# Normalised rows turned on TensorE as two 16-bit halves inside the next step's embedding, and copied by ScalarE alone

## The chip, the cores and the metric

One NeuronCore of a Trainium2 chip runs the whole kernel. The metric is the device time of one execution in microseconds (us), lower is better.

## What is computed

The reference embeds patches of x (4 x 64 x 512 x 64, float32), adds an attention that needs no softmax over tokens, and adds a mixture of experts. Cut to what matters:

```python
xf = rfft(patches, axis=-2, norm='ortho')          # patches of 16 steps, stride 8, 64 channels
h = concat([xf.real, xf.imag]) @ W.T               # 16384 rows of 256
# layer 0, on x = layernorm(h), per batch of 4096 rows
q, k, v = split(x @ W_qkv + b_qkv); q -= mean(q); k -= mean(k)
k2 = l2_normalize(k*k / (sum(k*k) + 1e-7), axis=rows)
q2 = l2_normalize(q*q / (sum(q*q) + 1e-7), axis=features)
h = h + (v + (q2 @ (k2.T @ v)) / 64) @ W_out + b_out
# experts, on y = layernorm(h): the best two of eight
h = h + y + sum over e of combine[:, e] * (gelu(y @ w1[e] + b1[e]) @ w2[e] + b2[e])
```

## The kernel before

The engines are TensorE (PE, matmuls), ScalarE (ACT), VectorE (DVE), GpSimd (POOL) and SyncE (SP). The 16384 rows are 128 tiles of 128 rows, 32 tiles to a batch. The program has three stages: steps with an embedding (s = 0 to 127), in which from s = 40 on the attention of tile u = s - 40 (`LEAD` = 40) runs as well; the last steps without an embedding (to s = 180); and the experts, 142 blocks of 256 rows. Every engine has its own queue, written out by hand in the loop over s, and waits on semaphores; what stands in a queue is done in that order.

Step s does for the first half of the model: `embed(s)` (L277 to L279 with `w_tok`), 24 matmuls into bank 0 in which each product is made of three (high x high, low x high, high x low); ScalarE's `keep_h(s)` (L770) copies the tile to `h_a`; VectorE's `h_stats(s)` (L1075) takes its mean and variance; every fourth step the variances become scales. Four steps later `normalise(t)`, t = s - 4, makes `xn32` (L742), its 16-bit high half `xn_hi` (L745), and VectorE the low half `xn_lo` (L1059). `turn(t)`, in the same step, turns `xn32` with two float32 transposes into a half of a bank (L486); `xnT_high` (ScalarE, L777) copies it as 16-bit numbers to `xnT`, and `xnT_low` (VectorE, L1080) subtracts that from the bank and writes the low half. One step later `keys(t)` multiplies `xnT` with `w_k` (L277 to L279, L498), `square_keys` (ScalarE, L784) squares them and sums them, `key_scale` (VectorE, L1086 and L1090) makes `k_scale`, and in the next step `keys_high` (L751), `fourth_keys` (L757), `k2_low` (L1064), POOL's `add_k4` (L1390) and TensorE's `add_kx` follow. `x_high` (L764) and `x_low` (L1069) split a piece of the input for the next chunk of four embeddings.

For the second half of the model, step s does `turn_2` (four 16-bit transposes, L566) with ScalarE's copy `keep_turned` into `xn2T` (L844), `product_1` (`w_vo`), `product_2` (`m_at`, which waits for `xn2T` of the same step, as both lie in bank 6), and `keys`; VectorE's `add_attention` (L1141, L1146, L1150); ScalarE's `normalise_2` (L833, L835, L838) and `q2_high` (L816). The steps with s%4 = 0 have the queries of four tiles on TensorE (12 matmuls with `w_q`), which wait for VectorE's `before` (`place`, L1190); those with s%4 = 1 the squares of the queries on ScalarE (L792, L802); s%4 = 2 the routing product; s%4 = 3 sums of norms, the choice of experts and its ranks, and the variances.

ScalarE's order in a step: `keys_high`, `normalise`, `fourth_keys`, `normalise_2`, `x_high`, `keep_h`, `xnT_high`, `keep_turned`, `q2_high`, the step's own of the four, `square_keys`. VectorE's: `add_attention`, `k2_low`, `xn_low`, `x_low`, `h_stats`, `xnT_low`, `xn2_low` (L1160), `q2_low` (L1112), the step's own, `key_scale`. TensorE's: `embed`, `turn`, `turn_2`, `add_kx`, `product_1`, `product_2`, `keys`, the step's own.

From t = 36 on `turn` writes the half of bank 1 beside the keys, so that `keys(t)` waits for both copies of tile t + 1, which was turned in the same step.

## Time and profile before

| | us |
|---|---|
| median of 3 runs (lowest to highest) | 1845.22 (1839.43 to 1847.42) |
| the profiled execution's own time | 1842.99 |
| its span, first to last instruction | 1840.7 |
| PE busy in the span | 1545.9 (84%) |
| DVE busy | 1144.7 (62%) |
| ACT busy | 1089.6 (59%) |
| POOL busy | 808.4 (44%) |

The span is what the trace's times count from. A busy share is a mean over stages with different limits: the embeddings take the first 984 us or so of the span, the steps without them follow up to about 1215 us, and then come the experts. In a row of the timeline the first number is the start in us, the second the duration, and a bracket tells how long the engine had been idle and whose result ended that; neighbours on one engine overlap in their records, so what an instruction costs its queue is the distance to the next start.

### The profile page before, as it was taken

The numbers are of one execution on the slowest core, as the hardware profiler recorded it, in microseconds if no ns is written. First come the engines' busy times: TensorE is split into PE (matmuls) and PEld (weight loads), VectorE is DVE, ScalarE is ACT, GpSimd is POOL, SyncE is SP. The second block draws the span as 40 slices with busy tenths as digits, with TensorE's granted clock in tenths as the row PEclk, the third lists the DMA queues.
The fourth block names the chain that finished last, engine by engine and source line by source line (L and its number), as shares of the span: only waits on it lengthen the run. The fifth ranks groups of instructions, "written<-read, shape, count | busy, mean of one in ns | idle before, by whom it ended". The sixth has DMA issues, their size and how long they took to land. (4 is left out here: it accounts for less than half of the span.)

```text
span 1840.7 us, 45216 instructions
## 1 busy us (share of the span) xinstructions
PE 1545.9 (84%) x13769; PEld 1331.7 (72%) x13769; DVE 1144.7 (62%) x3867; ACT 1089.6 (59%) x2756; POOL 808.4 (44%) x672
## 2 busy tenths in 40 slices
PE   7999999888989889989898747741999999899995
PEld 6899888777878778877777535530887777777774
DVE  5466676676776676766676677662655555555553
ACT  1577767777767777767777556640544444444442
POOL 0011111233333333333333323451788888788887
PEclk9999999999999999999998869975999999999998
DMA  3433322333433333433322353324788888788886
GB/s 97 119 89 90 91 77 85 100 113 108 123 100 111 112 119 105 123 94 118 110 89 82 113 158 101 122 101 152 133 142 143 136 145 139 129 140 141 141 145 93
DMA packets 175271, 212.99 MB, mean 116 GB/s; under 512 B 21440, under 2 KB 148544, under 8 KB 174912
## 3 DMA queue, kind: packets, MB, share of 16 engines
q1 hardware_dynamic: 121856, 139.03, 26.5%
q0 software_dynamic: 53184, 71.08, 22.9%
q8 instruction: 121, 1.98, 0.4%
q14 instruction: 110, 0.90, 0.2%
HBM read 100.68 MB, written 109.35 MB: 114 GB/s over the span
## 5 line engine op out<-in xcount | busy, mean ns | idle before, releaser
L1415 POOL DMA_INDIRECT out<-y_all,row_at x284 | 452.6, 1594 | 131.6 <-issue 51.0
L1390 POOL TENSOR_TENSOR k4acc<-k4acc,k 128x256 f32<-128x256 f32 x124 | 94.6, 763 | 636.9 <-ACT k L757 636.9
L1396 POOL DMA_INDIRECT xs_rows<-xrow,slot_u x256 | 259.4, 1013 | 168.1 <-DVE slot_u L1199 92.0
L277 PE MATMUL bank<-w_tok,x_hi 128*128 128x256 f32 x1024 | 304.6, 297 | 19.9 <-DVE m_at L1133 8.6
L278 PE MATMUL bank<-w_tok,x_lo 128*128 128x256 f32 x1024 | 291.3, 285 | 0.0
L279 PE MATMUL bank<-w_tok,x_hi 128*128 128x256 f32 x1024 | 291.3, 284 | 0.0
L858 ACT ACTIVATE g_all<-bank,col 128x256 f32<-128x256 f32 x284 | 119.1, 470 | 209.1 <-PE bank L279 209.1
L277 PEld LDWEIGHTS bank<-w_tok,x_hi 128*128 128x128 f32 x1024 | 197.5, 193 | 27.7 <-issue 20.7
L278 PEld LDWEIGHTS bank<-w_tok,x_lo 128*128 128x128 f32 x1024 | 198.0, 193 | 0.6
L279 PEld LDWEIGHTS bank<-w_tok,x_hi 128*128 128x128 f32 x1024 | 197.7, 193 | 0.0
L1069 DVE TENSOR_TENSOR x_lo<-x_raw,x_hi 128x576 fp32r<-128x576 f32 x124 | 100.9, 814 | 117.9 <-ACT x_hi L764 117.5
L277 PE MATMUL bank<-xT_all,w 128*128 128x256 f16 x568 | 156.3, 275 | 20.3 <-issue 19.1
L874 ACT ACTIVATE y_all<-bank,gate 128x256 f32<-128x256 f32 x284 | 119.0, 470 | 72.9 <-PE bank L662 72.9
L277 PE MATMUL bank<-w,g_hi_all 128*128 x568 | 154.8, 273 | 2.4 <-DVE g_lo_all L1289 2.4
L278 PE MATMUL bank<-xT_all,w 128*128 128x256 f16 x568 | 156.6, 276 | 0.0
L279 PE MATMUL bank<-xT_all,w 128*128 128x256 f16 x568 | 155.5, 274 | 0.0
L279 PE MATMUL bank<-w,g_hi_all 128*128 x568 | 154.8, 273 | 0.0
L278 PE MATMUL bank<-w,g_lo_all 128*128 x568 | 154.8, 273 | 0.0
L630 PE MATMUL bank<-ident,xg_all 128*128 128x128 f16 x1136 | 88.3, 221 | 68.2 <-DMA xg_all<-xs_rows 47.9
L630 PEld LDWEIGHTS bank<-ident,xg_all 128*128 128x128 f16 x1136 | 72.3, 99 | 83.1 <-issue 49.5
L1296 DVE TENSOR_SCALAR gate<-tanh_g 128x2 f32<-128x2 f32 x142 | 28.9, 204 | 154.3 <-DMA out<-y_all,row_at 151.8
L751 ACT ACTIVATE k_hi<-k,k_scale 128x256 f16<-128x256 f32 x128 | 65.2, 509 | 92.5 <-DVE k_scale L1090 92.5
(226 smaller groups left out, 4606.6 us busy)
## 6 DMA issues: line engine op xcount, KB each, us to landing
x_raw<-x_in SPq DMA_DIRECT2D x128, 288.0 KB, 3.3
xg_all<-xs_rows SPq DMA_DIRECT2D x142, 258.0 KB, 3.3
h_rows<-h_a SPq DMA_DIRECT2D x128, 128.0 KB, 1.8
h_b<-h_rows SPq DMA_DIRECT2D x128, 128.0 KB, 3.3
out<-h_b SPq DMA_DIRECT2D x128, 128.0 KB, 3.2
xs_rows<-xnT SPq DMA_DIRECT2D x18, 258.0 KB, 2.8
out<-y_all,row_at POOLq DMA_INDIRECT x284
xs_rows<-xrow,slot_u POOLq DMA_INDIRECT x256, 3.0
```

The source lines that it names most:

```text
L277: eng.matmul(o, hi, w_hi, start=first, stop=False, skip_group_check=free)
L278: eng.matmul(o, lo, w_hi, start=False, stop=False, skip_group_check=free)
L279: return eng.matmul(o, hi, w_lo, start=False, stop=last, skip_group_check=free)
L630: mm = pe.transpose(o[:, x * BLOCK + hh * P:x * BLOCK + hh * P + P], xg[n % UC][:, hh, x * P:x * P + P], ident16[:, :])
L751: act.activation(k2_hi[:, t % 2, :], k2[:, t % 2, :], ACT.Copy, scale=k_scale[:, t % 2:t % 2 + 1])\
L858: ins = act.activation(g32[n % UC][:, f * BLOCK:f * BLOCK + BLOCK], half(1 + n % 2, f), ACT.Gelu, scale=1.0 / WS, bias=col_1[:, ds(e, 1), ...
L874: ins = act.activation(y[n % YR][:, hh * D:hh * D + D], half(3, hh), ACT.Copy, scale=gate[:, n % YR, hh:hh + 1])
L1069: dve.tensor_tensor(x_lo[:, c % 2, q * XQ:(q + 1) * XQ], x_raw[:, q, :], x_hi[:, c % 2, q * XQ:(q + 1) * XQ].bitcast(F32), ALU.subtract).t ...
L1296: dve.tensor_scalar(gate[:, r, :], tanh_g[:, r, :], (-0.5 if second(n) else 0.5) / WS, 0.5 / WS, ALU.mult, ALU.add)
L1390: pool.tensor_tensor(k4acc[:, p, :], k4acc[:, p, :], k4[:, t % 2, :], ALU.add).then_inc(k4_added, 1)
L1396: pool.indirect_dma_start(xs_rows[x], bass.IndirectOffsetOnAxis(slot_u[:, t // 4 % 2, t % 4, x:x + 1], 0), xrow[:, t % RING, :].bitcast(F3 ...
L1415: pool.indirect_dma_start(out, bass.IndirectOffsetOnAxis(row_at[:, r, hh:hh + 1], 0), y[r][:, hh * D:hh * D + D], None, compute_op=ALU.add)\
```

## The change

`turn` reads the two 16-bit halves `xn_hi` and `xn_lo` in place of `xn32`: four 16-bit transposes into the same half of bank 1 for every tile, in place of two float32 ones. It is called for tile s - 5, one step later than before, from within `embed(s)`, after the twelfth of its 24 matmuls (the last five tiles are turned behind the embeddings). ScalarE copies all four pieces, high and low, with one instruction (`keep_xnT`, 512 columns) in place of `xnT_high`'s 256, and it does so ahead of `normalise_2`, for tile s - 5. VectorE's `xnT_low` is gone. `keys(t)` waits for that one copy of its own tile. `normalise` no longer waits for the turn of two tiles back, but of four.

```diff
+            def turn(t):
+                pe.wait_ge(xn_hi_made, t + 1)
+                pe.wait_ge(xn_lo_made, t + 1)
+                if t >= 1:
+                    pe.wait_ge(k2_made, t)
+                o = half(1, 0).bitcast(F16)
+                for x, rows in enumerate((xn_hi, xn_lo)):
+                    for d in range(DC):
+                        mm = pe.transpose(o[:, (2 * x + d) * P:(2 * x + d) * P + P], rows[:, t % 4, d * P:d * P + P],
+                                          ident16[:, :])
+                mm.then_inc(xn_turned, 1)
...
                     mm = three(pe, o, hi, lo, w_tok[:, 0, k, :], w_tok[:, 1, k, :], k == 0, k == KC - 1)
+                    if k == KC // 2 - 1 and g >= 5:
+                        turn(g - 5)
                 mm.then_inc(h_made, 1)
...
             def keys(t):
-                ahead = t + 2 if ALONE <= t + 1 < ALL else t + 1
-                pe.wait_ge(xnT_hi_made, ahead)
-                pe.wait_ge(xnT_lo_made, ahead)
+                pe.wait_ge(xnT_made, t + 1)
...
-                if 0 <= s - 4 < ALL:
-                    turn(s - 4)
+                if ALL <= s < ALL + 5:
+                    turn(s - 5)
...
                 if t >= 2:
-                    act.wait_ge(xn_turned, t - 1)
                     act.wait_ge(xn_lo_made, t - 1)
                 if t >= 4:
                     act.wait_ge(kx_added, t - 3)
+                    act.wait_ge(xn_turned, t - 3)
...
-            def xnT_high(t):
+            def keep_xnT(t):
                 act.wait_ge(xn_turned, t + 1)
                 if t >= LEAD:
                     act.wait_ge(p1_made, t - LEAD + 1)
                 at = t % LEAD * P
-                act.activation(xnT[:, 0, :, at:at + P], turn_at(t).rearrange("p (c t) -> p c t", c=DC), ACT.Copy)\
-                   .then_inc(xnT_hi_made, 1)
+                act.activation(xnT[:, :, :, at:at + P],
+                               half(1, 0).bitcast(F16).rearrange("p (x c t) -> p x c t", x=2, c=DC), ACT.Copy)\
+                   .then_inc(xnT_made, 1)
...
                     fourth_keys(s - 6)
+                if 0 <= s - 5 < ALL:
+                    keep_xnT(s - 5)
                 if 0 <= u - 5 < ALL:
                     normalise_2(u - 5)
...
                     keep_h(s)
-                if 0 <= s - 4 < ALL:
-                    xnT_high(s - 4)
...
-            def xnT_low(t):
-                dve.wait_ge(xnT_hi_made, t + 1)
-                at = t % LEAD * P
-                dve.tensor_tensor(xnT[:, 1, :, at:at + P], turn_at(t).rearrange("p (c t) -> p c t", c=DC),
-                                  xnT[:, 0, :, at:at + P], ALU.subtract).then_inc(xnT_lo_made, 1)
```

How it moves the queues is shown at three places. First, ScalarE's queue in a step with both halves of the model (s%4 = 1). Before (L757 is `fourth_keys`, L833 to L838 `normalise_2`, L764 `x_high`, L770 `keep_h`, L777 `xnT_high`, L844 `keep_turned`, L816 `q2_high`):

```order
L757 ACTIVATE k<-k,k_scale 128x256 [waits k4_added]
L833 ACTIVATE xn_32<-h_b,norm_by,rstd 128x256 [waits rows_stored0,rstd2_made,xn2_lo_made]
L835 ACTIVATE h_b<-h_b,norm_by 128x256
L838 ACTIVATE xrow<-xn_32 128x256 [waits xn2_made]
L764 ACTIVATE x_hi<-x_raw 128x576 [waits h_made,x_in1]
L770 ACTIVATE h_a<-bank 128x256 [waits h_spilled1,h_made]
L777 ACTIVATE xnT<-bank 128x2x128 [waits p1_made,xn_turned]
L844 ACTIVATE xn2T<-bank 128x512 [waits logits_made,xn2_turned]
L816 ACTIVATE q_hi<-q 128x256 [waits p2_made,q2_made]
```

Now, with the line numbers of the changed kernel (L749 `fourth_keys`, L769 the new copy, L826 `normalise_2`, L756 `x_high`, L762 `keep_h`, L837 `keep_turned`):

```order
L749 ACTIVATE k<-k,k_scale 128x256 [waits k4_added]
L769 ACTIVATE xnT<-bank 128x4x128 [waits p1_made,xn_turned]
L826 ACTIVATE xn_32<-h_b,norm_by,rstd 128x256 [waits rows_stored0,rstd2_made,xn2_lo_made]
L828 ACTIVATE h_b<-h_b,norm_by 128x256
L831 ACTIVATE xrow<-xn_32 128x256 [waits xn2_made]
L756 ACTIVATE x_hi<-x_raw 128x576 [waits h_made,x_in1]
L762 ACTIVATE h_a<-bank 128x256 [waits h_spilled1,h_made]
L837 ACTIVATE xn2T<-bank 128x512 [waits logits_made,xn2_turned]
L809 ACTIVATE q_hi<-q 128x256 [waits p2_made,q2_made]
```

The copy has grown from two to four pieces of 128 columns and stands five places earlier, ahead of `normalise_2` and `x_high`. The second place is TensorE's queue at the end of an embedding before:

```order
L277 MATMUL bank0<-w_tok,x_hi 128x256
L278 MATMUL bank0<-w_tok,x_lo 128x256
L279 MATMUL bank0<-w_tok,x_hi 128x256
L486 MATMUL bank1<-ident,xn32 128x128 x2
L566 MATMUL bank6<-ident16,xrow 128x128 x4
L277 MATMUL bank2<-xn_hi,k2_hi 128x257
L278 MATMUL bank2<-xn_hi,k2_lo 128x257
```

and in the middle of one now (the end of it has `turn_2` directly behind the last L279):

```order
L278 MATMUL bank0<-w_tok,x_lo 128x256
L279 MATMUL bank0<-w_tok,x_hi 128x256
L461 MATMUL bank1<-ident16,xn_hi 128x128 x2
L461 MATMUL bank1<-ident16,xn_lo 128x128 x2
L277 MATMUL bank0<-w_tok,x_hi 128x256
L278 MATMUL bank0<-w_tok,x_lo 128x256
```

The transposes stand between the twelfth and the thirteenth matmul of the embedding and read the two 16-bit halves. The third place is VectorE's queue behind `x_low` in a step with s%4 = 0, before (L1080 is `xnT_low`, L1160 `xn2_low`):

```order
L1069 TENSOR_TENSOR x_lo<-x_raw,x_hi 128x576
L1075 BN_STATS st<-h_a 128x6
L1080 TENSOR_TENSOR xnT<-bank,xnT 128x2x128
L1160 TENSOR_TENSOR xrow<-xn_32,xrow 128x256
L1112 TENSOR_TENSOR q_lo<-q,q_hi 128x256
```

and now:

```order
L1062 TENSOR_TENSOR x_lo<-x_raw,x_hi 128x576
L1068 BN_STATS st<-h_a 128x6
L1147 TENSOR_TENSOR xrow<-xn_32,xrow 128x256
L1099 TENSOR_TENSOR q_lo<-q,q_hi 128x256
L1141 TENSOR_SCALAR q_guard<-q_n 128x4
```

One instruction of the queue is gone, and nothing else moved.

## Rows read from the trace of the kernel before

**Rows 1.** The page's first line: span and instructions.

```profile
span 1840.7 us, 45216 instructions
```

**Rows 2.** Windows, 300 to 1020 us: length, busy us of each engine, granted clock, DMA.

```profile
300.00:1020.00 720.00, 641.34 (x5672) 563.48 (x5671) 492.53 (x1872) 529.27 (x1315) 225.96 (x242) 0.99 0.36 106
```

**Rows 3.** Waits, 300 to 1020 us: us in total, times, longest us.

```profile
DVE x_lo L1069 <- ACT x_hi L764: 90.2, 74, 1.8
...
ACT k_hi L751 <- DVE k_scale L1090: 64.7, 79, 1.6
...
PE bank L277 <- ACT xn2T L844: 29.9, 38, 1.2
ACT h_a L770 <- PE bank L279: 24.7, 22, 4.1
```

**Rows 4.** Timeline of ACT, step s = 84 (s%4 = 0).

```profile
612.10 0.51 ACT L751 ACTIVATE k_hi<-k,k_scale 128x256 f16<-128x256 f32 x1 [0.82 <-DVE k_scale L1090]
...
614.00 0.59 ACT L833 ACTIVATE xn<-h_b,norm_by,rstd 128x256 f32<-128x256 f32 x1
...
615.86 0.36 ACT L770 ACTIVATE h_a<-bank 128x256 f32<-128x256 f32 x1
616.12 0.36 ACT L777 ACTIVATE xnT<-bank 128x256 f16<-128x256 f32 x1
616.39 0.58 ACT L844 ACTIVATE xn2T<-bank 128x512 f16<-128x512 f16 x1
616.87 0.41 ACT L816 ACTIVATE q_hi<-q 128x256 fp32r<-128x256 f32 x1
```

**Rows 5.** Timeline of DVE, the same step, from `x_low` to `place`.

```profile
615.99 0.76 DVE L1069 TENSOR_TENSOR x_lo<-x_raw,x_hi 128x576 fp32r<-128x576 f32 x1 [0.34 <-ACT x_hi L764]
...
617.00 0.41 DVE L1080 TENSOR_TENSOR xnT<-bank,xnT 128x256 f16<-128x256 f32 x1
617.33 0.41 DVE L1160 TENSOR_TENSOR xrow<-xn,xrow 128x256 f16<-128x256 f32 x1
...
619.54 0.17 DVE L1190 TENSOR_TENSOR before<-before,chunk_sel 128x16 f16<-128x16 f16 x1
```

**Rows 6.** Timeline of PE: embedding of s = 84, its queries, embedding of s = 85.

```profile
611.97 0.36 PE L277 MATMUL bank<-w_tok,x_hi 128*128 128x256 f32 x1
...
619.87 0.38 PE L277 MATMUL bank<-xnT,w_q 128*128 128x512 f16 x1 [1.03 <-DVE before L1190]
...
622.27 0.47 PE L277 MATMUL bank<-w_tok,x_hi 128*128 128x256 f32 x1
...
625.32 0.38 PE L486 MATMUL bank<-ident,xn 128*128 128x128 f32 x2
625.54 0.39 PE L566 MATMUL bank<-ident,xrow 128*128 128x128 f16 x4
625.76 0.27 PE L277 MATMUL bank<-xn_hi,k_hi 128*128 128x257 f16 x1
```

**Rows 7.** Timeline of ACT, step s = 85 (s%4 = 1).

```profile
622.72 0.59 ACT L833 ACTIVATE xn<-h_b,norm_by,rstd 128x256 f32<-128x256 f32 x1
...
625.52 0.38 ACT L770 ACTIVATE h_a<-bank 128x256 f32<-128x256 f32 x1 [0.85 <-PE bank L279]
...
626.07 0.60 ACT L844 ACTIVATE xn2T<-bank 128x512 f16<-128x512 f16 x1
```

**Rows 8.** Groups of `x_low`, 60 to 245 us, then 300 to 1020 us: busy, mean ns, idle before.

```profile
L1069 DVE TENSOR_TENSOR x_lo<-x_raw,x_hi 128x576 fp32r<-128x576 f32 x37 | 34.5, 932 | 18.9 <-ACT x_hi L764 18.6
...
L1069 DVE TENSOR_TENSOR x_lo<-x_raw,x_hi 128x576 fp32r<-128x576 f32 x76 | 57.6, 758 | 90.2 <-ACT x_hi L764 90.2
```

**Rows 9.** Group of `turn_2`'s transposes, 300 to 1020 us: busy, mean ns, idle before.

```profile
L566 PE MATMUL bank<-ident,xrow 128*128 128x128 f16 x336 | 32.7, 220 | 0.0
```

**Rows 10.** Timeline of ACT: `keep_h` of steps 83 and 87.

```profile
607.30 0.37 ACT L770 ACTIVATE h_a<-bank 128x256 f32<-128x256 f32 x1
...
641.47 0.36 ACT L770 ACTIVATE h_a<-bank 128x256 f32<-128x256 f32 x1
```

More of the change, by code:

```diff
@@ L232, in build @@
         xn_made, xn_hi_made, xn_lo_made = sem("xn_made"), sem("xn_hi_made"), sem("xn_lo_made")
-        xn_turned, xnT_hi_made, xnT_lo_made = sem("xn_turned"), sem("xnT_hi_made"), sem("xnT_lo_made")
+        xn_turned, xnT_made = sem("xn_turned"), sem("xnT_made")
         k_made, k2_made, k_scaled = sem("k_made"), sem("k2_made"), sem("k_scaled")
@@ L298, in chain_at @@
             return (b, k) if s >= TILES and b < B else (None, None)
-        ALONE = LEAD - 4
-        def turn_at(t):
-            return half(7 if t < ALONE else 1, 0)
         def row_tile(t):
@@ L475, in embed @@
                     mm = three(pe, o, hi, lo, w_tok[:, 0, k, :], w_tok[:, 1, k, :], k == 0, k == KC - 1)
+                    if k == KC // 2 - 1 and g >= 5:
+                        turn(g - 5)
                 mm.then_inc(h_made, 1)
-            def turn(t):
-                pe.wait_ge(xn_made, t + 1)
-                if 1 <= t < ALONE:
-                    pe.wait_ge(xnT_hi_made, t)
-                    pe.wait_ge(xnT_lo_made, t)
-                if t >= ALONE:
-                    pe.wait_ge(k2_made, t - 1)
-                for d in range(DC):
-                    mm = pe.transpose(turn_at(t)[:, d * P:d * P + P], xn32[:, t % 2, d * P:d * P + P], ident[:, :])
-                mm.then_inc(xn_turned, 1)
             def keys(t):
-                ahead = t + 2 if ALONE <= t + 1 < ALL else t + 1
-                pe.wait_ge(xnT_hi_made, ahead)
-                pe.wait_ge(xnT_lo_made, ahead)
+                pe.wait_ge(xnT_made, t + 1)
                 if t >= 1:
@@ L548, in product_1 @@
             def product_1(u):
-                if u == 0:
-                    pe.wait_ge(xnT_hi_made, ALONE)
-                    pe.wait_ge(xnT_lo_made, ALONE)
                 if u >= 1:
@@ L1332, in _ @@
                     h_stats(s)
-                if 0 <= s - 4 < ALL:
-                    xnT_low(s - 4)
                 if s % 4 == 3 and s < ALL:
```

## The prediction

> **What bounds the kernel now.** I read the page first, for its span alone [rows 1]: the profiled execution took 1843.0 us, 2.3 us more than this span, and the median of the runs, 1845.2 us, lies 2.2 us above it. The change touches only the steps with an embedding, the first two of three stages, so the second view is the windows [rows 2]. The reader is to see that no engine is full in 300 to 1020 us, where most of these steps lie: TensorE is busy for 641 of 720 us, at its full clock (0.99 granted), ScalarE for 529, VectorE for 493. The bound is then a ring of waits, and the third view shows it [rows 3]. VectorE waits for `x_hi` of ScalarE in 74 steps. ScalarE waits for VectorE's `k_scale` in 79. TensorE waits for `xn2T` of ScalarE in 38, and ScalarE waits for TensorE's embedding, before `keep_h`, only in 22. The steps come in groups of four, and these counts sort them (84 steps lie in the window, 21 groups):
>
> - From `k_hi` to the copy `xn2T`, ScalarE runs without a gap in three of the four steps (the second half of one: [rows 4]). TensorE waits for that copy, up to 1.2 us at a time [rows 3] and longest in the step with s%4 = 2, computes the second product and the keys, and ScalarE squares them: a ring of ScalarE and TensorE.
> - In steps with s%4 = 3 and 0, VectorE closes the ring: after `x_hi` it goes from `x_lo` through its queue to `before` or to `k_scale` without a stop longer than 0.3 us (first rows of that queue and its end [rows 5]), and in the step with s%4 = 0 TensorE's queries wait 1.03 us for `before` [rows 6].
> - Only in the step with s%4 = 1, whose embedding starts behind those queries, does ScalarE have slack: 0.85 us ahead of `keep_h` [rows 7].
>
> **The change, part by part.** All ScalarE prices are from start to start, since neighbours overlap.
>
> *The copy on ScalarE.* The old copy of 128x256 float32 takes 0.27 us of the queue (616.39 - 616.12 [rows 4]). The new one reads 512 16-bit columns of PSUM and writes 512. Its nearest row is L844, 512 16-bit columns in and out: 616.87 - 616.39 = 0.48 us [rows 4]. Its form differs only in that the output lies in four pieces of 128. Lower end 0.27, if bytes counted and not columns (512 halves fill the PSUM bytes of 256 floats); upper end 0.58, L844's whole duration [rows 4], if the four pieces cost it its overlap. I take 0.48. On this the Trainium skill speaks against the change: "ScalarE: Activation LUTs", What ACT_TABLE_LOAD costs, says that a copy pays per element, 16-bit and 32-bit alike, some 0.83 ns each over a fixed 186 ns, and that neighbours overlap by 93 ns. By that the copy would cost an estimated 0.52 us and the sum below would be 3 us more (84 steps x 0.04). The two rows agree with the per-element half of it: 256 more columns cost 0.21 us more.
>
> *Where it stands.* It moves from behind `keep_h` to ahead of `normalise_2`, so it now delays `x_hi` by 0.48 us, while `xn2T` gains back the 0.27.
>
> *VectorE* loses `xnT_low`: 617.33 - 617.00 = 0.33 us of its queue [rows 5].
>
> *TensorE.* Two float32 transposes leave (625.54 - 625.32 = 0.22 us) and four 16-bit ones come, which cost 625.76 - 625.54 = 0.22 us as `turn_2` shows [rows 6]: no difference in work, but they now lie inside the embedding, so `h_made` comes 0.22 us later and the wait for the transposes is met half-way. TensorE no longer waits for a `normalise` of the same step. SP's and POOL's queues keep their order; every transfer is asked for some 0.3 us later in its step and has a step or more in hand.
>
> Now the groups of four, each shift against the step before:
>
> 1. s%4 = 3 to 0: through `x_hi`, `x_lo` and VectorE's queue, +0.48 - 0.33 = +0.15 us.
> 2. s%4 = 0 to `before`, the queries and the next embedding: +0.15 us again. The copy waits for nothing here, if narrowly: this step's embedding starts at 611.97 [rows 6] and its tile is turned some 1.9 us later (as in item 3, with an embedding 0.1 us shorter, 611.97 to 614.93), at 613.9, while ScalarE comes to the copy at 614.00, where `normalise_2` starts now [rows 4].
> 3. s%4 = 1: **a new wait**. The embedding starts at 622.27 [rows 6]; twelve of its 24 matmuls, the four transposes and their way to ScalarE end 2.03 us later, at 624.30: 1.61 for the first half (the whole takes 3.05, to 625.32, and the matmuls behind the first start every 0.12 us, so the second half takes 1.44), 0.38 for the transposes, about the span of `turn_2`'s [rows 6], and 0.04 to the start on ScalarE. ScalarE would come to the copy at 622.72, where `normalise_2` starts now [rows 7]. It waits 1.6 us instead of the 0.85 later, and behind it in ScalarE's queue stand the copy 0.48, `normalise_2` and `x_high` 1.86 (614.00 to 615.86) and `keep_h` 0.26 [rows 4]: `xn2T` starts 2.03 + 2.60 = 4.63 us after the embedding's start, where it starts 3.80 after it today (626.07 - 622.27): +0.83 us. The squares of the queries and the keys follow it directly.
> 4. s%4 = 2 to 3: the ScalarE ring, +0.48 - 0.27 = +0.21 us.
>
> A group becomes 0.15 + 0.15 + 0.83 + 0.21 = 1.34 us longer; with 21 groups that is 28.1 us. At the three batch starts the embedding also starts late, and a wait as in item 3 takes the place of item 1's shift: 3 x 0.68 = 2.0 us. In the first stage (some 32 steps without attention) the ring of x_lo, h_stats, k_scale and ScalarE is as long as TensorE's work. It gains 0.48 - 0.33 = 0.15 us a step, but `x_lo` takes 932 ns there beside POOL's addition and 758 ns in the next stage, where it comes later behind that addition [rows 8], and the new copy pushes them apart. So -0.02 to +0.15 us a step, -1 to +5 us in all; I take 2, since the step with the variances has both the longer way to `x_hi` and the late `keep_h`. In the stage without embeddings only the last five copies remain, and the experts behind it wait for neither copy nor transposes: nothing there.
>
> Sum: 28.1 + 2.0 + 2 = 32.1 us; 1843.0 + 32.1 = 1875.1 us against the profiled execution, and **1877.3 us** for the median. A measurement of this kernel tells about 0.5% (9 us) from no change.
>
> **The rivals.**
>
> *No new wait.* If the embedding of s%4 = 1 starts early enough, item 3 shrinks to -0.27 + 0.22 = -0.05, and the group to 0.46 us: 9.7 + 2 = 12 us, so 1857. For it: the step leaves ScalarE slack, and the first two groups lack the wait for `before`. Against it: 2.03 us is long against that slack. 0.13.
>
> *A dearer or cheaper copy.* The group is 4 x copy - 0.58. At 0.58 it is 1.74: 36.5 + 5 = 41.5 us, 1887. At 0.27 it is 0.50: 10.5 + 2 = 12.5 us, 1858. 0.07 for near the upper end, 0.04 for near the lower.
>
> *The copy hides, and its savings show (faster).* Place: ScalarE's wait for `k_scale` ahead of `k_hi`, 64.7 us in 79 steps [rows 3]. If VectorE's queue came to its end at the same time whatever `x_hi` does, ScalarE would pay the copy out of that wait, and VectorE's 0.33 would count twice a group, ScalarE's 0.27 and item 3's 0.05 once: -0.98 us, -21 us, 1824. It decides from the point where the copy costs less than 0.33 us, or where `x_lo` does not wait for `x_hi`. Against it: `x_lo` waits for `x_hi` 90.2 us in 74 of the steps [rows 3]. 0.08.
>
> *Dear transposes.* If the four cost their mean duration of 0.22 us each in a row [rows 9] and not the 0.055 between starts, item 3 becomes +1.5 us: 21 x 0.66 = 14 us more, 1891. The Trainium skill has such a rule ("TensorE: Matmul & The Clock Gate", Part 4): a 16-bit transpose of this size costs about 275 ns in a kernel, which would make it 1896. The four of `turn_2`, 0.22 us for all behind one another at a clock of 0.99, speak against it here. 0.03.
>
> That the change does not do what it says is excluded by the order: 128 VectorE instructions fewer, 256 transposes more.
>
> **How the numbers follow.** The forecast, with a copy of 0.45 to 0.52 us and the first stage at its bounds, has 0.61 and gives 1871 to 1884; 0.04 is left for no visible change by something that I don't see. Slower by over 0.5% (above 1854.5): 0.61 + 0.13 + 0.07 + 0.04 + 0.03, less 0.04 for what of the second and of the cheap copy falls below, 0.84. Faster (below 1836): 0.08. Between: 0.08. The range takes in the second case, the cheap copy and the dear one and leaves out the faster case and the dear transposes: 1855 to 1887 us.
>
> **What the profile would show.** Right: ScalarE's new copy at about 590 ns, 128 times; in steps with s%4 = 1 a wait of 1.4 to 1.7 us ahead of it for the transposes, 20 or so times; the wait ahead of `keep_h` gone there; `keep_h` every 35.5 us per group where it is 34.2 now (607.30 to 641.47, the same step one group on [rows 10]); TensorE's wait for `xn2T` longer by 0.2 us in the step with s%4 = 2. Wrong: groups of 34.2 us or less; ScalarE waiting ahead of `k_hi` as much less as the copy costs; or the wait ahead of the copy absent.

## The result and the profile after

The changed kernel takes 1879.73 us (median of 4 runs, 1878.37 to 1881.83), the kernel before 1846.32 (4 runs): a ratio of 1.019, 95% interval 1.016 to 1.022. The forecast was 1877.3 us, 32.1 us more than before; the medians differ by 33.4 us, the two profiled executions (1842.99 and 1879.72 us) by 36.7. The first lines of the page, profiled execution:

```profile
span 1877.5 us, 45597 instructions
...
PE 1570.4 (84%) x14025; PEld 1343.8 (72%) x14025; DVE 1096.1 (58%) x3739; ACT 1117.9 (60%) x2756; POOL 819.9 (44%) x672
```

The span is 36.8 us longer than before [rows 1]. VectorE has 49 us less work and ScalarE 28 us more, and neither is full. Waits from 300 to 1060 us of the span (84 steps or a few more, as in [rows 3]):

```profile
DVE x_lo L1062 <- ACT x_hi L756: 164.9, 77, 3.8
...
ACT k_hi L743 <- DVE k_scale L1077: 61.8, 80, 1.6
PE bank L277 <- ACT xn2T L837: 48.8, 79, 1.4
ACT xnT L769 <- PE bank L461: 40.2, 25, 4.9
```

Three things have moved against [rows 3]. VectorE's wait for `x_hi` went from 90 to 165 us: in each step it has one subtraction less to do, and `x_hi` comes behind the copy. TensorE's wait for `xn2T` comes in 79 steps instead of 38. And `ACT h_a <- PE bank`, 24.7 us before, is gone; in its place stands a new wait of the copy for the transposes, 40 us. The step with s%4 = 1 (s = 85) on ScalarE, the counterpart of [rows 7]:

```profile
644.15 0.60 ACT L769 ACTIVATE xnT<-bank 128x512 f16<-128x512 f16 x1 [1.51 <-PE bank L461]
644.65 0.59 ACT L826 ACTIVATE xn<-h_b,norm_by,rstd 128x256 f32<-128x256 f32 x1
...
646.51 0.36 ACT L762 ACTIVATE h_a<-bank 128x256 f32<-128x256 f32 x1
646.78 0.59 ACT L837 ACTIVATE xn2T<-bank 128x512 f16<-128x512 f16 x1
```

and its embedding on TensorE, the counterpart of the last rows of [rows 6]:

```profile
642.10 0.47 PE L277 MATMUL bank<-w_tok,x_hi 128*128 128x256 f32 x1
...
643.60 0.28 PE L279 MATMUL bank<-w_tok,x_hi 128*128 128x256 f32 x1
643.72 0.28 PE L461 MATMUL bank<-ident,xn_hi 128*128 128x128 f16 x2
643.84 0.28 PE L461 MATMUL bank<-ident,xn_lo 128*128 128x128 f16 x2
643.92 0.36 PE L277 MATMUL bank<-w_tok,x_hi 128*128 128x256 f32 x1
644.12 0.28 PE L278 MATMUL bank<-w_tok,x_lo 128*128 128x256 f32 x1
...
645.44 0.40 PE L558 MATMUL bank<-ident,xrow 128*128 128x128 f16 x4
```

The copy starts 2.05 us after the embedding's start and waits 1.51 us for that; `xn2T` starts 4.68 us after it, where it did 3.80 before. The transposes take 0.20 us from start to start, and the first float32 product behind them another 0.20 where one inside a row of them takes 0.12 (643.60 to 643.72).

**The map of the ring.** The most useful view of this kernel is the distance from one `k_hi` (the first work of ScalarE's step) to the next, sorted by s%4. The two ends of it for the step with s%4 = 3:

```profile
623.53 0.51 ACT L743 ACTIVATE k_hi<-k,k_scale 128x256 f16<-128x256 f32 x1 [0.46 <-DVE k_scale L1077]
...
625.29 0.58 ACT L769 ACTIVATE xnT<-bank 128x512 f16<-128x512 f16 x1
625.77 0.59 ACT L826 ACTIVATE xn<-h_b,norm_by,rstd 128x256 f32<-128x256 f32 x1
...
632.08 0.51 ACT L743 ACTIVATE k_hi<-k,k_scale 128x256 f16<-128x256 f32 x1 [0.74 <-DVE k_scale L1077]
```

Here 8.55 us, where it is 8.42 in the kernel before; the copy itself costs the queue 0.48. The same distance, taken from the starts of all these rows in each trace: the main stage as the mean of 11 groups (of the 17 with s = 52 to 116, without the three around each of the two batch starts), the first stage as the mean of 6 (s = 12 to 32).

| kernel | main: 0→1 | 1→2 | 2→3 | 3→0 | group | first: 0→1 | 1→2 | 2→3 | 3→0 | group |
|---|---|---|---|---|---|---|---|---|---|---|
| before | 8.65 | 9.33 | 7.57 | 8.42 | 33.97 | 4.53 | 4.45 | 4.45 | 5.68 | 19.1 |
| changed | 8.66 | 10.22 | 7.77 | 8.62 | 35.28 | 4.56 | 4.70 | 4.60 | 5.64 | 19.5 |
| e1_turn_first | 8.67 | 9.37 | 7.77 | 8.62 | 34.43 | 5.04 | 5.05 | 5.05 | 5.64 | 20.8 |
| e2_copy_back | 8.35 | 9.86 | 7.77 | 8.15 | 34.13 | 5.34 | 5.14 | 5.15 | 5.35 | 21.0 |
| m1_between | 8.38 | 9.37 | 7.78 | 8.34 | 33.86 | 5.06 | 4.87 | 4.87 | 5.36 | 20.2 |
| m2_last_main | 8.35 | 9.85 | 7.29 | 8.15 | 33.64 | as changed | | | | 19.5 |
| m3_turn_first_main | 8.67 | 9.37 | 7.77 | 8.62 | 34.44 | as changed | | | | 19.5 |
| m5_dve_copies | 8.35 | 9.40 | 7.29 | 8.28 | 33.32 | as m1 | | | | 20.2 |
| n1_by_step | 8.35 | 9.37 | 7.30 | 8.15 | 33.16 | as changed | | | | 19.5 |
| n2_first_stage | 8.45 | 9.37 | 7.30 | 8.14 | 33.26 | 4.74 | 4.60 | 4.57 | 5.83 | 19.7 |
| n3_late_turn | 8.41 | 9.08 | 7.30 | 8.15 | 32.94 | as changed | | | | 19.5 |
| p1_first_of_step | 8.34 | 9.08 | 7.30 | 8.14 | 32.87 | 4.26 | 4.26 | 4.55 | 5.35 | 18.4 |

Most intervals repeat to 0.02 us within a kernel. The main exception is 0→1. In the kernel before it is 8.26 or 8.27 us in the two groups of the eleven in which VectorE does not stop, and 8.51 to 8.88 us in the others, where it stops once or twice for 0.2 to 0.4 us ahead of small instructions, without waiting for anything that the profile shows ("issue"). The changed kernel's 3→0 varies too: 8.55 us in most groups, up to 8.87 in the others.

### The profile page after: what moved, and what is told of

Read it like the earlier page. It is cut to its first block and busy times, and to the rows that moved or that the text cites. A ratio compares the mean times of both kernels' runs of the same rounds, so it can differ in the third digit from the quotient of the medians.

```text
span 1877.5 us, 45597 instructions
## 1 busy us (share of the span) xinstructions
PE 1570.4 (84%) x14025; PEld 1343.8 (72%) x14025; DVE 1096.1 (58%) x3739; ACT 1117.9 (60%) x2756; POOL 819.9 (44%) x672
## 5 line engine op out<-in xcount | busy, mean ns | idle before, releaser
L1381 POOL DMA_INDIRECT xs_rows<-xrow,slot_u x256 | 271.3, 1060 | 168.1 <-DVE slot_u L1186 91.0
L277 PE MATMUL bank<-w_tok,x_hi 128*128 128x256 f32 x1024 | 315.4, 308 | 19.8 <-DVE m_at L1120 8.6
L279 PE MATMUL bank<-w_tok,x_hi 128*128 128x256 f32 x1024 | 291.1, 284 | 0.0
L1062 DVE TENSOR_TENSOR x_lo<-x_raw,x_hi 128x576 fp32r<-128x576 f32 x124 | 94.8, 765 | 220.1 <-ACT x_hi L756 219.8
L279 PEld LDWEIGHTS bank<-w_tok,x_hi 128*128 128x128 f32 x1024 | 197.9, 193 | 0.0
L279 PE MATMUL bank<-xT_all,w 128*128 128x256 f16 x568 | 156.3, 275 | 0.0
L279 PE MATMUL bank<-w,g_hi_all 128*128 x568 | 154.8, 273 | 0.0
L277 PE MATMUL bank<-m_at,q_hi 128*128 128x256 f32 x256 | 86.6, 338 | 51.6 <-ACT xn2T L837 51.5
```

Source lines behind the costliest of these rows:

```text
L277: eng.matmul(o, hi, w_hi, start=first, stop=False, skip_group_check=free)
L279: return eng.matmul(o, hi, w_lo, start=False, stop=last, skip_group_check=free)
L1062: dve.tensor_tensor(x_lo[:, c % 2, q * XQ:(q + 1) * XQ], x_raw[:, q, :], x_hi[:, c % 2, q * XQ:(q + 1) * XQ].bitcast(F32), ALU.subtract).t ...
L1381: pool.indirect_dma_start(xs_rows[x], bass.IndirectOffsetOnAxis(slot_u[:, t // 4 % 2, t % 4, x:x + 1], 0), xrow[:, t % RING, :].bitcast(F3 ...
```

## The experiments

Each expectation speaks of the changed kernel unless it says otherwise. The kernels of one block ran beside the same runs of the kernel before.

### First block: one part at a time (kernel before 1845.43 us)

**e1_turn_first.** The transposes behind the first product of the embedding, not the twelfth.

```diff
-                    if k == KC // 2 - 1 and g >= 5:
+                    if k == 0 and g >= 5:
```

> The changed kernel, its four transposes behind the first three matmuls of the embedding and not behind the twelfth. If the forecast's item 3 is right (the wait of ScalarE's copy for the transposes is what costs 0.9 us of each group of four steps), the wait falls from 1.5 us to about 0.5, keep_h waits for the embedding again, and a group loses 0.9 us: 21 x 0.9 = 19 us less than the change, about 1861, 0.8% above the kernel before. Rival (the whole 1.37 us comes from the copy's longer work and its place ahead of x_high, the wait is paid by the slack behind it): no difference from the change, 1.8% above before.

Measured: 1870.23 us, ratio 1.014 (1.012 to 1.016). In the main stage 1→2 fell from 10.22 to 9.37 and nothing else moved, 0.85 us a group, as expected: the wait for the transposes is what the step with s%4 = 1 pays, and all of it. The total missed (1861 was expected), since the first stage became 1.3 us a group slower. TensorE stands still there for ScalarE's squares, since the transposes write the bank of the keys (10.3 us in 22 steps, 100 to 215 us). One of them:

```profile
184.93 0.27 PE L461 MATMUL bank<-ident,xn_hi 128*128 128x128 f16 x2 [0.90 <-ACT k L777]
```

**e2_copy_back.** The copy where `xnT_high` stood, behind `keep_h`.

```diff
-                if 0 <= s - 5 < ALL:
-                    keep_xnT(s - 5)
...
                     keep_h(s)
+                if 0 <= s - 5 < ALL:
+                    keep_xnT(s - 5)
```

> The changed kernel with its one change of ScalarE's order undone: the 512-column copy stands behind keep_h, where the narrow one stood; transposes stay inside the embedding. My theory: x_hi is no longer delayed, so the two steps that VectorE closes gain its 0.33 us each against the kernel before, the step with s%4 = 1 has +0.42 and s%4 = 2 has +0.21, a group -0.03 us: within 3 us of the kernel before. Rival (the wider copy or the transposes inside the embedding cost wherever they stand): 15 us or more above the kernel before.

Measured: 1868.66 us, ratio 1.013 (1.011 to 1.015). In the main stage 0→1 and 3→0 are 0.30 and 0.27 us shorter than before (VectorE's 0.33), 1→2 is 0.53 longer, 2→3 0.20: a group of 34.13, 0.16 over before. The total missed again, by the first stage (21.0 us a group). `keys` waits there for a copy of the same step, which waits for everything ahead of it on ScalarE:

```profile
180.07 0.28 PE L277 MATMUL bank<-w_k,xnT 128*128 128x256 f16 x1 [0.37 <-ACT xnT L769]
...
185.22 0.28 PE L277 MATMUL bank<-w_k,xnT 128*128 128x256 f16 x1 [0.38 <-ACT xnT L769]
```

The two starts are 5.15 us apart, which is the length of that ring: keys, `square_keys`, `k_scale`, `k_hi` and all of ScalarE's step to the copy, keys.

**e4_dve_extra.** VectorE does an added subtraction of 128x256 into a buffer that nobody reads, where `xnT_low` stood; its result is used for nothing.

```diff
...
                 dve.bn_stats(st[:, g % 4, :], h_a[:, g % HA, :])
+                if g >= 4:
+                    dve.wait_ge(idle_made, g - 4)
+                    dve.tensor_tensor(idle[:, :], xn32[:, g % 2, :], h_a[:, g % HA, :], ALU.subtract).then_inc(idle_made, 1)
```

> The changed kernel with a VectorE subtraction of 128x256 into an unused tile where xnT_low stood (some 0.42 us, 0.33 from start to start); it adds no result. If VectorE's queue closes two of four steps, a group gets 0.66 us longer, 14 us, and the first stage up to 7: 1894 to 1901, 2.6% to 3.0% above before. Rival (VectorE's queue is not on the path, removing xnT_low was worth nothing): as the change, 1.8% above.

Measured: 1910.86 us, ratio 1.035 (1.032 to 1.038). By step: 1→2 and 2→3 unchanged (10.19, 7.78), 3→0 from 8.55 in the undisturbed groups to 8.90 in all of them, +0.35, the price of the instruction. So VectorE closes the ring in that step and not in the other two. 0→1 rose by more than the expected 0.33: mean 9.57, single ones from 8.80 to 10.45, and with it the total missed its range. Two things lie on top of the instruction's price there. One is VectorE's own stops. In the group of 8.80 there is none, and it stands 0.34 above the same group of the changed kernel (8.46); in the group of 10.45 there are two (waits, 424 to 434 us):

```profile
DVE r_q L1148 <- issue: 0.4, 1, 0.4
DVE slot_u L1191 <- issue: 0.3, 1, 0.3
```

The other is TensorE's granted clock. In seven of the eleven groups, the one of 10.45 among them, it is 0.50 (1.2 GHz) for 3 us or so in the embedding of this step, which follows a wait of TensorE of 1.02 us in all eleven. The embedding's first 3.6 us in the group of 8.80 and in that of 10.45 (21 matmuls where there were 36):

```profile
386.28:389.90 3.62, 3.62 (x36) 3.50 (x36) 3.12 (x12) 3.56 (x8) 1.26 (x2) 1.00 0.01 2
422.17:425.80 3.63, 3.63 (x21) 3.54 (x21) 3.10 (x12) 2.59 (x6) 1.27 (x2) 0.53 0.03 6
```

The transposes come late with it, in six of the seven groups so late that the copy waits for them, which it does in none of the four at full clock:

```profile
425.14 0.60 ACT L771 ACTIVATE xnT<-bank 128x512 f16<-128x512 f16 x1 [0.98 <-PE bank L463]
```

0.7 us of stops and 0.98 of that wait are the 1.65 us between the two groups, to 0.03. So in 0→1 only the steps at full clock show what VectorE's instruction costs: 8.80 us without a stop, 9.36 to 9.42 in the three with two.

**e5_copy_twice.** ScalarE copies the same pieces a first time into a buffer that nobody reads.

```diff
+                act.wait_ge(idle_made, t)
+                act.activation(idle[:, :], half(1, 0).bitcast(F16), ACT.Copy).then_inc(idle_made, 1)
                 act.activation(xnT[:, :, :, at:at + P],
```

> The changed kernel with the 512-column copy done twice, first into an unused tile; it adds no result. By the forecast's sum a group is 4 x copy longer, so another 0.48 us adds 1.92 us a group, 40 us, and about 12 in the first stage: 1932, 4.6% above before. Rival (only the ring of ScalarE pays the copy, VectorE's steps don't): two of four steps, 20 us and 6: 1906, 3.2% above.

Measured: 1939.3 us, ratio 1.052 (1.050 to 1.054). 0→1, 1→2 and 3→0 are 0.52, 0.48 and 0.49 us longer, and so is 2→3 in seven of the 11 groups (8.26); in the other four it is 1.6 to 1.9 us longer. The four are those in which TensorE's granted clock falls to half, behind a wait for `xn2T` that is as long in the others (1.92 us; 1.99 in one of the four). The stretch behind that wait, in one of the seven and in one of the four (the last three numbers are granted clock and DMA):

```profile
421.02:424.00 2.98, 2.98 (x44) 2.86 (x45) 2.13 (x7) 1.44 (x5) 0.00 (x0) 1.00 0.84 236
458.19:461.80 3.61, 3.61 (x38) 3.09 (x39) 1.53 (x5) 1.15 (x4) 0.00 (x0) 0.53 0.75 224
```

The keys, and behind them `k_scale` and `k_hi`, come that much later. A copy ahead of `x_high` costs its whole 0.48 us in every one of the four steps, none of it hides; the steps at half clock are why the total passes the expected 1932 us. The first stage is 1.4 us a group slower, some 10 us up to s = 40, where 12 were expected.

### Second block: place and engine of the copy (kernel before 1844.25 us)

**m1_between.** The copy between `x_high` and `keep_h` in all steps.

```diff
-                if 0 <= s - 5 < ALL:
-                    keep_xnT(s - 5)
...
                     x_high(s // 4 + 1, s % 4)
+                if 0 <= s - 5 < ALL:
+                    keep_xnT(s - 5)
                 if s < ALL:
                     keep_h(s)
```

> The changed kernel with ScalarE's copy moved from ahead of normalise_2 to between x_high and keep_h, in every step; the transposes stay inside the embedding. My account (a price counts only where the copy stands ahead of what the next engine waits for): x_high is no longer behind the copy, so the steps 3 to 0 and 0 to 1 gain VectorE's 0.33 us each against the kernel before; in the step with s%4 = 1 the copy fits into ScalarE's wait for the embedding (-0.05, the transposes inside the embedding +0.22 against the old copy's -0.27); 2 to 3 stays at +0.21. Group 34.0 - 0.50 = 33.5 us, 21 groups -10.5 us; the first stage, where the copy is done before keep_h and keys wait for nothing, at the kernel before's 19.0 us a group or 0.3 less. Total 1845.4 - 10.5 - 1 = 1834 us (1828 to 1840). Rival (the copy costs its 0.48 us wherever it stands in ScalarE's queue, as the queue is the bound): group 35.2 or so, 1870 to 1880. Second rival: the transposes inside the embedding are what costs; then this kernel is no better than 1870 either.

Measured: 1851.44 us, ratio 1.004 (1.002 to 1.005), so 28 us faster than the changed kernel by the place of one instruction. 1→2 returns to 9.37, 0→1 falls to 8.38. 3→0 is 8.34 and not 8.09: the copy still holds up `keep_h` and what follows it (8.15 in e2 and m2, where it stands behind `keep_h`). The first stage is slower again, by 1.1 us a group against before, with the ring of e2 less the length of `keep_h` (the weight loads of keys, which read `xnT`, wait for the copy in 22 steps of 100 to 215 us, 12.5 us in all). I had written that nothing waits there, and that was wrong.

**m2_last_main.** From step 45 on the copy behind `keep_turned`, before that as in the change.

```diff
-                if 0 <= s - 5 < ALL:
+                if 0 <= s - 5 < ALL and s < LEAD + 5:
                     keep_xnT(s - 5)
...
                     keep_turned(u - 6)
+                if 0 <= s - 5 < ALL and s >= LEAD + 5:
+                    keep_xnT(s - 5)
```

> The changed kernel with the copy behind keep_turned from step 45 on, and as in the change before that. Main stage by my account, against the kernel before: VectorE's 0.33 us gained in the steps 3 to 0 and 0 to 1, in s%4 = 1 the copy now stands ahead of the squares (+0.22 - 0.27 + 0.48 = +0.43), 2 to 3 -0.27 since xn2T no longer stands behind a copy. Group 34.0 - 0.50 = 33.5 us, 21 groups -10.5 us. First stage and first batch start as in the changed kernel, +3 and up to +3. Total 1845.4 - 10.5 + 3 to 6 = 1838 to 1841 us. Rival (the copy costs its time anywhere in the queue): group 35.2, 1878. If keys, which now wait for a copy of the same step, close a ring as they did in the first stage with the copy behind keep_h, the group is over 34.5 and the total over 1856.

Measured: 1842.44 us, ratio 1.001 (0.999 to 1.003). 2→3 falls to 7.29, 3→0 to 8.15, 0→1 to 8.35, all below the kernel before; 1→2 stays at 9.85, since the copy now stands ahead of the squares of the queries. The first stage is the changed kernel's again.

**m3_turn_first_main.** As e1, from step 45 on only.

```diff
-                    if k == KC // 2 - 1 and g >= 5:
+                    if k == (0 if g >= LEAD + 5 else KC // 2 - 1) and g >= 5:
```

> The changed kernel with the transposes behind the first product of the embedding from step 45 on, and in its middle before that: the earlier run with them first everywhere lost 8.5 us in the first stage alone, where TensorE stood still for square_keys. By my account the group is 0.85 us shorter than the changed kernel's, 34.35 us, and the first stage is the changed kernel's: 1879.7 - 21 x 0.85 = 1862 us (1859 to 1865). If instead the embedding's start in s%4 = 1 is not what the copy's wait hangs on, the group stays at 35.2 and the time at 1880.

Measured: 1859.56 us, ratio 1.009 (1.006 to 1.012): 20 us less than the changed kernel, 18 of them by the group (0.84 x 21); in the profiled executions 2.6 more are the clock at the first batch start (last section).

**m5_dve_copies.** As m1, but from step 45 on VectorE makes the copy in steps with s%4 = 1 and 2, behind `h_stats`.

```diff
+                if 0 <= s - 5 < ALL and not (s >= LEAD + 5 and s % 4 in (1, 2)):
+                    keep_xnT(s - 5)
...
+            def copy_xnT(t):
...
+                dve.tensor_copy(xnT[:, :, :, at:at + P],
+                                half(1, 0).bitcast(F16).rearrange("p (x c t) -> p x c t", x=2, c=DC))\
+                   .then_inc(xnT_made, 1)
...
+                if 0 <= s - 5 < ALL and s >= LEAD + 5 and s % 4 in (1, 2):
+                    copy_xnT(s - 5)
```

> As the run with the copy between x_high and keep_h, but from step 45 on VectorE makes the copy (one instruction of 512 16-bit columns, behind h_stats, where its subtraction stood) in the steps with s%4 = 1 and 2, where ScalarE sets the pace. My account: 2 to 3 becomes -0.27 in place of +0.21, the rest as there: group 34.0 - 0.98 = 33.0 us, total 1834 - 10 = 1824 us (1818 to 1834). Rival: VectorE's copy of 512 columns costs its queue more than the subtraction's 0.33 us, and key_scale at its end closes the ring in these steps: group 33.5 or more, no gain over the other run (1834 or above).

Measured: 1842.96 us, ratio 0.999 (0.998 to 1.001). 1824 us was expected. The group is 33.32 against the expected 33.0, above all by 3→0, 8.28 where VectorE's whole 0.33 would have given 8.09; the first stage costs the 7 us of m1 that I had not counted. VectorE's copy is cheap (all of them, 300 to 1000 us; duration in ns, shortest, median and longest):

```profile
L1075 DVE COPY xnT<-bank x42: 401/407/420, 300.5 to 996.6; 128x512 f16<-128x512 f16 x42
L769 ACT ACTIVATE xnT<-bank x42: 572/575/597, 306.6 to 987.6; 128x512 f16<-128x512 f16 x42
```

### Third block: each step's own place (kernel before 1847.93 us)

**n1_by_step.** From step 45 on, between `x_high` and `keep_h` where s%4 = 1, behind `keep_turned` where not; ScalarE makes every copy.

```diff
-                if 0 <= s - 5 < ALL:
+                if 0 <= s - 5 < ALL and s < LEAD + 5:
                     keep_xnT(s - 5)
...
+                if 0 <= s - 5 < ALL and s >= LEAD + 5 and s % 4 == 1:
+                    keep_xnT(s - 5)
                 if s < ALL:
                     keep_h(s)
                 if 0 <= u - 6 < ALL:
                     keep_turned(u - 6)
+                if 0 <= s - 5 < ALL and s >= LEAD + 5 and s % 4 != 1:
+                    keep_xnT(s - 5)
```

> The changed kernel with the copy placed by what each step waits for, from step 45 on: between x_high and keep_h in steps with s%4 = 1, behind keep_turned in the other three; before step 45 as in the change. Each interval from k_hi to k_hi should be the shortest that any of the runs so far showed for it: 8.35 us (s%4 = 0 to 1), 9.37, 7.29, 8.15, together 33.16 us where the kernel before has 33.97. First stage as in the change (+2.6 us). Total 1844.3 - 21 x 0.81 + 2.6 = 1830 us (1826 to 1834). Rival: the four steps are one ring, and what one of them gains the next waits away; then the group is that of the copy between x_high and keep_h or behind keep_turned everywhere, 33.6 to 33.9, and the time 1840 to 1845.

Measured: 1830.59 us, ratio 0.991 (0.989 to 0.993). The four intervals come out as taken from four different kernels: 8.35, 9.37, 7.30, 8.15. They add up; the rival of one ring, in which a gain is waited away, is out.

**n2_first_stage.** As n1, and before step 45 the copy ahead of `fourth_keys`.

```diff
+                if 0 <= s - 5 < ALL and s < LEAD + 5:
+                    keep_xnT(s - 5)
                 if 0 <= s - 6 < ALL:
                     fourth_keys(s - 6)
-                if 0 <= s - 5 < ALL:
-                    keep_xnT(s - 5)
...
```

> The run with the copy placed by step, and before step 45 the copy one place earlier, ahead of fourth_keys and not behind it. If the first stage is a ring of keys, square_keys, k_scale, k_hi and the copy (19.44 us a group with the copy behind fourth_keys, 20.10 with x_high between as well), this takes fourth_keys' 0.40 us a step out of it and TensorE's own work of about 19.0 us a group is the bound: 19.0 to 19.1 a group, 2.6 to 3 us less in all, 1827 to 1828. Rival (VectorE's queue behind x_hi, as my prediction had it, sets the first stage): 19.44 as before, no gain.

Measured: 1833.01 us, ratio 0.993 (0.991 to 0.995), no gain over n1, and the first stage is slower, 19.7. Neither theory had it. The wait of keys' weight loads for the copy is down to 1.4 us in 6 steps (12.5 in 22 in m1), but the steps 1→2 and 2→3 stay at 4.6 us, not 4.5. What the trace shows for them is TensorE's own work: an embedding cut in two takes 3.24 us from its start to what follows it (median of the changed kernel's, in both stages), one in one piece 2.95. That is 0.29 for the transposes inside it, not 0.22. (Both are worked out from the first start of each embedding to the start of what stands behind it.) Why 0→1 (4.74) and the step with the variances (5.83) are longer than the changed kernel's stays open.

**n3_late_turn.** From step 45 on the transposes behind `turn_2`, outside the embedding, and VectorE copies where s%4 = 1.

```diff
-                    if k == KC // 2 - 1 and g >= 5:
+                    if k == KC // 2 - 1 and 5 <= g < LEAD + 5:
                         turn(g - 5)
...
+                if LEAD + 5 <= s < ALL + 5:
+                    turn(s - 5)
...
+                if 0 <= s - 5 < ALL and s >= LEAD + 5 and s % 4 != 1:
+                    keep_xnT(s - 5)
...
+                if 0 <= s - 5 < ALL and s >= LEAD + 5 and s % 4 == 1:
+                    copy_xnT(s - 5)
```

> As the run with the copy placed by step, but from step 45 on the transposes stand behind turn_2, outside the embedding, and in steps with s%4 = 1 VectorE makes the copy, behind h_stats. keep_h is 0.22 us earlier against the embedding's start, which counts only in s%4 = 1: 9.37 - 0.22 = 9.15 us there, the others as in that run. Group 32.95, total 1830 - 21 x 0.22 = 1825 to 1826 us. Rival: keys now waits for the transposes, and the copy behind them, at the end of the same step: groups of 33.2 or more, no gain over that run.

Measured: 1824.87 us, ratio 0.987 (0.985 to 0.990). 1→2 falls by 0.29, the whole price of cutting the embedding. That it comes from there and not from VectorE's copy is shown by m5, which had VectorE copy in this step too, with the embedding cut, and took 9.40. Its step with s%4 = 1 on VectorE:

```profile
616.90 0.43 DVE L1070 BATCH_NORM_STATS2 st<-h_a 128x6 f32<-128x256 f32 x1 [0.57 <-ACT h_a L762]
617.24 0.41 DVE L1077 COPY xnT<-bank 128x512 f16<-128x512 f16 x1
617.57 0.41 DVE L1158 TENSOR_TENSOR xrow<-xn,xrow 128x256 f16<-128x256 f32 x1
```

The copy of 512 16-bit columns takes 0.33 us of VectorE's queue, exactly what the subtraction of 256 float32 columns took [rows 5]. ScalarE takes 0.48 us for the same work, and took 0.27 for 256 float32 columns [rows 4]. The Trainium skill ("VectorE: DVE Perf Modes", Why PSUM operands drop a tier) says that an operand in PSUM allows VectorE at most two elements a cycle for 16-bit numbers and one for float32. The two equal distances of 0.33 us agree with that.

### Last: the first stage (kernel before 1845.11 us, 5 rounds)

**p1_first_of_step.** n3, with the transposes of the first stage ahead of the embedding, in bank 7, and the copy ahead of `keys_high`.

```diff
+                if 1 <= t < ALONE:
+                    pe.wait_ge(xnT_made, t)
+                if t >= ALONE:
                     pe.wait_ge(k2_made, t)
-                o = half(1, 0).bitcast(F16)
+                o = turn_at(t)
...
+                if 0 <= s - 5 < ALONE:
+                    keep_xnT(s - 5)
                 if 0 <= s - 6 < ALL:
                     keys_high(s - 6)
```

(`turn_at` is half of bank 7 for t < `ALONE` = 35, of bank 1 from there on.)

> As the run with the late transposes from step 45 on (group 32.94 us there). In the first stage, up to s = 39, the transposes stand ahead of the embedding, in half of bank 7, so that they wait for the copy before and not for square_keys, and ScalarE copies as the first work of its step, ahead of keys_high, where it waits for k_scale 0.46 us a step anyway. The trace of the run with the copy ahead of fourth_keys gave a group of 19.62 us as 4.68, 4.54, 5.83 and 4.57 from k_hi to k_hi: TensorE's own work (an embedding cut in two takes 3.24 us, one in one piece 2.95) in three of them, and ScalarE's and VectorE's chain to the variances in the 5.83. Now TensorE's step is 2.95 + 0.22 + 0.66 + 0.65 + 0.05 = 4.5 us three times, and the variance step loses the 0.48 us of the copy: 5.2 to 5.35. Group 18.7 to 18.9 us where that run has 19.44: 0.6 x 9 = 5 us less, 1820 us (1817 to 1823). Rivals: the copy, at the head of the step, holds up k_hi by its whole 0.48 us, because k_scale is no later than the copy's end; group 19.4 or more, 1825 or above. Or the transposes at the head wait for something of TensorE's own step and the group is over 20, as with the transposes first in the earlier run: 1833 or above.

Measured: 1817.43 us, ratio 0.985 (0.983 to 0.986), a version that beats both kernels: 28 us below the one before and 62 below the changed one. The embedding in one piece takes 2.95 us here from its start to what follows it. In its first stage ScalarE copies while VectorE makes `k_scale`:

```profile
163.44 0.19 ACT L787 ACTIVATION_READ_ACCUMULATOR k<-bank 128x1 f32 x1
163.53 0.59 ACT L779 ACTIVATE xnT<-bank 128x512 f16<-128x512 f16 x1
164.09 0.51 ACT L753 ACTIVATE k_hi<-k,k_scale 128x256 f16<-128x256 f32 x1
```

`k_hi` waits for `k_scale` 2.5 us in 7 steps (100 to 215 us), before 18.0 in 24: the copy has moved into that wait. The first stage falls by 1.1 us a group against the changed kernel, and below the kernel before. It fell further than expected (18.41 against 18.7 to 18.9): two of the three steps that were to take TensorE's 4.5 us take 4.26. How much each of the two moves (transposes, copy) gave was not separated.

## Why the prediction held, and where it did not

- **Item 3, the new wait (+0.83).** Measured +0.88 by the rows of s = 85 and +0.89 by the table. It was taken as 2.03 + 2.60; it is 2.05 + 2.63. The wait itself, 1.51 us there, was given as 1.4 to 1.7. e1 and m3 took the wait away and got back 0.85. The profile has 25 such waits of the copy between 300 and 1060 us, and none ahead of `keep_h`. The step is right, and the rival of no new wait is out.
- **Items 1 and 2 (+0.15 each).** 3→0 is +0.13 in most groups (8.42 to 8.55) and +0.20 as a mean. 0→1 is +0.14 and +0.20 in the two groups without a stop of VectorE (8.27 to 8.41, 8.26 to 8.46). As a mean it is +0.01 (8.65 to 8.66) where +0.15 was forecast: the kernel before has a second stop in several groups (8.8 to 8.9 us) which the changed kernel mostly lacks (8.71). The mechanism, copy less subtraction through VectorE's queue, is shown from both sides: e4 pays for VectorE there, e5 for ScalarE. The size of item 2 as a mean is missed.
- **Item 4 (+0.21).** +0.20; ScalarE closes this step, e4 leaves it as it is, m2 takes it to 7.29 by letting `xn2T` go ahead of the copy. In the steps with s%4 = 2 TensorE's wait for `xn2T` has a median of 1.44 us, 1.23 before: the 0.2 us that were forecast.
- **The group (+1.34).** +1.31 by the mean. That the sum comes so close is in part luck: item 2 fell 0.14 short, and items 1 and 3 were 0.05 and 0.06 over. The 20 groups from `keep_h` of s = 44 to that of s = 124 grew by 28.7 us, the batch starts among them.
- **The copy's price (0.48).** 0.48 us from 625.29 to 625.77 and 0.50 at 644.15; 128 copies at 581 ns. By the Trainium skill's rule ("ScalarE: Activation LUTs", What ACT_TABLE_LOAD costs) it would be an estimated 0.52; these rows are a little below it. The dear and the cheap copy are out.
- **TensorE (0.22 against 0.22).** Mis-sized: the transposes inside the embedding cost 0.29 where one reads the whole step (3.24 against 2.95), of which 0.08 is the first float32 product behind them. It does not enter item 3, since `keep_h` no longer waits for the embedding there; it enters the first stage, and n3 gains it back in 1→2 of the main stage. "Dear transposes", each at its mean duration, is out: four in 0.20 us. By the rule of the Trainium skill that stood beside it ("TensorE: Matmul & The Clock Gate", Part 4), about 275 ns each, they would be an estimated 1.1 us if each were paid in full; these rows differ from that.
- **The first stage (+2, bounds -1 to +5).** Measured +3.2 by the start of `keep_h` at s = 36, within the bounds, but by another mechanism than the term had. It was argued by VectorE's `x_lo` and the way to the variances; and `x_lo` did fall, from 932 [rows 8] to 760 ns, and 3→0 is 0.04 shorter. That the number fits is luck. The loss is TensorE's, in the steps 1→2 and 2→3: the cut embedding, and keys waiting for the copy (2.1 us in 6 steps, 100 to 215 us, and 3.8 in 6 of its weight loads). The same omission, that keys now waits for a copy of its own step, made my totals for e2, m1 and m5 wrong; e1's was the bank that the transposes share with the keys.
- **Batch starts (3 x 0.68).** The second and third grew by 2.25 and 1.98 us where a group grows by 1.31: 0.94 and 0.67 more. The first (from s = 36 to 40) grew by 3.1, of which 2.6 is the clock (last section).
- **Behind the embeddings (nothing).** From the last `k_hi` to the end the profiled executions take 812.9 us before and 814.6 after. The other runs lie between 809.5 and 817.3, so the 1.7 us are no more than their scatter.
- **The faster rival** (the copy out of ScalarE's wait for `k_scale`) is out for this change: that wait is 61.8 us in 80 steps, 64.7 in 79 before. But the wait itself is real room, from which p1 lives: an instruction *behind* the wait cannot use it, one *ahead* of it can. I had read it as what VectorE's queue leaves over, which it is, and not as a place.

## What to carry to other kernels

An instruction moved to another engine costs what stands behind it in that queue, step by step, so the first question is where in the queue it goes and the second how long it is: the change lost 33 us with the copy at one place and gained 17 with it at each step's own (n1). Measure the distance between two occurrences of one instruction, sorted by the kind of step; in the main stage such intervals added up over kernels, and the best one of each kind could be put together. In the first stage they did not come out as expected (n2), and where an interval jumps from group to group in one execution, look at the granted clock first (e4, e5). And when a consumer's data are made one step later than before, follow the new ring in every stage of the program, also where nothing seemed to change.

## Unexpected

**The granted clock at the first batch start.** Up to step 44 the queues of m3 and n1 are the changed kernel's own. Yet the step from 239 us on takes 12.15 us in the changed kernel and in n1 (as between `keep_h` of s = 39 and 40), and 9.51 in m2, m3 and n3. Windows, 245 to 248 us, of the changed kernel (length, busy of PE, PEld, DVE, ACT, POOL, granted clock, DMA):

```profile
245.00:248.00 3.00, 2.58 (x12) 2.61 (x12) 1.54 (x3) 0.20 (x1) 0.85 (x1) 0.50 0.00 0
```

and of m3_turn_first_main:

```profile
245.00:248.00 3.00, 2.98 (x26) 2.96 (x27) 1.16 (x2) 1.04 (x2) 0.87 (x1) 1.00 0.01 3
```

In both, and in n1, m2 and n3, TensorE had waited 2.17 us for `m_at` just ahead of this embedding. In the changed kernel and in n1 the clock that it was granted then is 0.50, 1.2 GHz, and the embedding takes 5.8 us (245.42 to the next matmul's start at 251.24); in the other three it is 1.00, 2.4 GHz. The same stands behind the odd groups of e4 and e5, where the clock fell behind waits of TensorE of 1.02 and 1.92 us in some steps and not in others. What decides between them was not found. The 2.6 us are some 8% of what was to be measured here, and nothing ties them to the change: n1 has them and m2, m3 and n3 have not, with the same queues up to there.

**A switch between kinds of matmuls.** The first float32 product behind 16-bit ones takes 0.20 us to the next start, the others 0.12. Work that is put inside a row of another kind pays for it once a visit.
